# New engine step lists, POOL divisions as tensor_scalar, and q/k/v weights earlier in the DMA queue

## What was changed

The four lists of steps are new orders of the same steps, with 5 steps `warm` added to PE's; the number of warm-up matmuls ahead of the list goes from 12 to 19. ACT now makes the high part of the first q/k weights ahead of the high part of x, and the normalisation of batch 1 on DVE moves behind its first masks. The division on POOL is a `tensor_scalar` with the reciprocal as a scalar column in place of a `tensor_tensor` with the reciprocal broadcast. The loads of the second and third part of the q/k/v weights stand ahead of the first adjacency mask and of x of batch 1. Some waits are added that the new orders need for reused buffers (`k_high`, `n_hi` and `a_hi` get one as `q_high` does). The diff, cut:

```diff
--- before.py
+++ after.py
-WARM_UP = 12
+WARM_UP = 19
...
 PE_ORDER = [
-    ('xT', 0, 0), ('xT', 0, 1), ('qk', 0, 0), ('qk', 0, 2), ('scores', 0, 0), ('scores', 0, 1),
-    ('qk', 0, 3), ('scores', 0, 2), ('scores', 0, 3), ('v', 0, 0), ('scores', 0, 4), ('scores', 0, 5),
-    ('turn', 0, 0), ('v', 0, 1), ('scores', 0, 6), ('scores', 0, 7), ('xT', 1, 0), ('turn', 0, 1),
...
+    ('xT', 0, 0), ('warm', 0, 0), ('warm', 0, 0), ('warm', 0, 0), ('xT', 0, 1), ('warm', 0, 0),
+    ('warm', 0, 0), ('qk', 0, 0), ('qk', 0, 2), ('scores', 0, 0), ('scores', 0, 1), ('qk', 0, 3),
+    ('scores', 0, 2), ('scores', 0, 3), ('v', 0, 0), ('scores', 0, 4), ('turn', 0, 0), ('scores', 0, 5),
...
 ACT_ORDER = [
-    ('x', 0, 0), ('wqkv', 0, 0), ('x', 0, 1), ('wqkv', 0, 1), ('wqkv', 0, 2), ('k', 0, 0),
-    ('q', 0, 0), ('q', 0, 1), ('q', 0, 2), ('wsq', 0, 0), ('k', 0, 1), ('q', 0, 3),
...
+    ('wqkv', 0, 0), ('x', 0, 0), ('x', 0, 1), ('wqkv', 0, 1), ('wqkv', 0, 2), ('k', 0, 0),
+    ('q', 0, 0), ('q', 0, 1), ('k', 0, 1), ('q', 0, 2), ('q', 0, 3), ('exp', 0, 0),
...
 DVE_ORDER = [
     ('stats1', 0, 0), ('stats1', 0, 1), ('normx', 0, 0), ('normx', 0, 1), ('wqkv', 0, 0), ('x', 0, 0),
-    ('x', 0, 1), ('stats1', 1, 0), ('stats1', 1, 1), ('normx', 1, 0), ('wqkv', 0, 1), ('normx', 1, 1),
-    ('k', 0, 0), ('q', 0, 0), ('q', 0, 1), ('wqkv', 0, 2), ('mask', 0, 0), ('mask', 0, 1),
...
+    ('x', 0, 1), ('wqkv', 0, 1), ('wqkv', 0, 2), ('stats1', 1, 0), ('stats1', 1, 1), ('k', 0, 0),
+    ('q', 0, 0), ('q', 0, 1), ('k', 0, 1), ('mask', 0, 0), ('mask', 0, 1), ('normx', 1, 0),
...
 POOL_ORDER = [
-    ('roots1', 0, 0), ('roots1', 0, 1), ('masks', 0, 0), ('roots1', 1, 0), ('roots1', 1, 1), ('wsq', 0, 0),
-    ('masks', 1, 0), ('divide', 0, 0), ('divide', 0, 2), ('divide', 0, 3), ('divide', 0, 4), ('divide', 0, 5),
...
+    ('roots1', 0, 0), ('roots1', 0, 1), ('roots1', 1, 0), ('masks', 0, 0), ('divide', 0, 0), ('fc1', 0, 0),
+    ('roots1', 1, 1), ('divide', 0, 2), ('divide', 0, 3), ('divide', 0, 4), ('divide', 0, 5), ('divide', 0, 6),
...
             load_x(0)
             load_wqkv(0)
+            load_wqkv(1)
+            load_wqkv(2)
             sp.dma_start(adj_words[:, 0], adj_d[0]).then_inc(adj_in[0], 16)
             load_x(1)
-            load_wqkv(1)
-            load_wqkv(2)
...
             def v_products(b, u):
                 ps = take_bank("v", b, u)
+                pe.wait_ge(xT_lo_done, at(2, b, u))
...
-                if j == 0 and c_out == 0:
+                if j == 0:
...
             def x_hi(b, u):
+                if b > 0:
+
+                    act.wait_ge(qk_ready, at(QK, b - 1, QK - 1) - 2)
+                    act.wait_ge(v_ready, at(2, b - 1, u))
                 act.wait_ge(xT_ready, at(2, b, u))
...
+            def head_scored(b, h):
+
+                if b > 0:
+                    act.wait_ge(scores_ready, at(TILES, b - 1, QT * h + QT - 1))
+
             def q_high(b, h):
                 own, _ = head_rows(h)
+                head_scored(b, h)
...
-                G.tensor_tensor(probs[:, i, :], probs[:, i, :], inv_total[:, i:i + 1].broadcast_to([P, TOKENS]),
-                                ALU.mult).then_inc(probs_done["pool"], 1)
+                G.tensor_scalar(probs[:, i, :], probs[:, i, :], inv_total[:, i:i + 1], 1.0,
+                                ALU.mult, ALU.mult).then_inc(probs_done["pool"], 1)
```

More of the change, by code:

```diff
@@ L46 @@
 PE_ORDER = [
-    ('xT', 0, 0), ('xT', 0, 1), ('qk', 0, 0), ('qk', 0, 2), ('scores', 0, 0), ('scores', 0, 1),
-    ('qk', 0, 3), ('scores', 0, 2), ('scores', 0, 3), ('v', 0, 0), ('scores', 0, 4), ('scores', 0, 5),
-    ('turn', 0, 0), ('v', 0, 1), ('scores', 0, 6), ('scores', 0, 7), ('xT', 1, 0), ('turn', 0, 1),
-    ('turn', 0, 2), ('scores', 0, 8), ('scores', 0, 9), ('turn', 0, 3), ('xT', 1, 1), ('turn', 0, 4),
-    ('scores', 0, 10), ('scores', 0, 11), ('shift', 0, 0), ('turn', 0, 5), ('scores', 0, 12), ('values', 0, 0),
@@ L52 @@
[L52 to L61, removed]
@@ L62 @@
-    ('turn', 1, 12), ('values', 1, 2), ('turn', 1, 13), ('fc1', 0, 0), ('fc1', 0, 1), ('turn', 1, 14),
[5 rows of a table removed]
-    ('attn', 1, 0), ('attn', 1, 1), ('next', 0, 0), ('nextb', 0, 0), ('next', 0, 1), ('next', 0, 2),
-    ('nextb', 0, 1), ('nextb', 0, 2), ('fc1', 1, 0), ('next', 0, 3), ('fc1', 1, 1), ('nextb', 0, 3),
[4 rows of a table removed]
-    ('next', 1, 2), ('nextb', 1, 0), ('nextb', 1, 1), ('nextb', 1, 2), ('next', 1, 3), ('nextb', 1, 3),
+    ('xT', 0, 0), ('warm', 0, 0), ('warm', 0, 0), ('warm', 0, 0), ('xT', 0, 1), ('warm', 0, 0),
@@ new lines @@
+    ('warm', 0, 0), ('qk', 0, 0), ('qk', 0, 2), ('scores', 0, 0), ('scores', 0, 1), ('qk', 0, 3),
+    ('scores', 0, 2), ('scores', 0, 3), ('v', 0, 0), ('scores', 0, 4), ('turn', 0, 0), ('scores', 0, 5),
+    ('scores', 0, 6), ('turn', 0, 1), ('scores', 0, 7), ('shift', 0, 0), ('scores', 0, 8), ('turn', 0, 2),
+    ('scores', 0, 9), ('turn', 0, 3), ('v', 0, 1), ('scores', 0, 10), ('scores', 0, 11), ('xT', 1, 0),
+    ('turn', 0, 4), ('xT', 1, 1), ('scores', 0, 12), ('turn', 0, 5), ('values', 0, 0), ('scores', 0, 13),
@@ new lines @@
+    ('turn', 0, 6), ('scores', 0, 14), ('turn', 0, 7), ('qk', 1, 0), ('qk', 1, 1), ('scores', 0, 15),
+    ('turn', 0, 8), ('turn', 0, 9), ('values', 0, 1), ('scores', 1, 0), ('turn', 0, 10), ('scores', 1, 1),
+    ('turn', 0, 11), ('qk', 1, 2), ('scores', 1, 2), ('qk', 1, 3), ('turn', 0, 12), ('scores', 1, 3),
+    ('turn', 0, 13), ('values', 0, 2), ('scores', 1, 4), ('scores', 1, 5), ('turn', 0, 14), ('turn', 0, 15),
+    ('scores', 1, 6), ('scores', 1, 7), ('v', 1, 0), ('values', 0, 3), ('turn', 1, 0), ('turn', 1, 1),
@@ new lines @@
+    ('scores', 1, 8), ('scores', 1, 9), ('v', 1, 1), ('scores', 1, 10), ('turn', 1, 2), ('wo', 0, 0),
+    ('turn', 1, 3), ('wo', 0, 1), ('scores', 1, 11), ('turn', 1, 4), ('turn', 1, 5), ('values', 1, 0),
+    ('turn', 1, 6), ('turn', 1, 7), ('scores', 1, 12), ('scores', 1, 13), ('turn', 1, 8), ('turn', 1, 9),
+    ('values', 1, 1), ('nT', 0, 0), ('nT', 0, 1), ('scores', 1, 14), ('turn', 1, 10), ('yT', 0, 0),
+    ('turn', 1, 11), ('yT', 0, 1), ('scores', 1, 15), ('attn', 0, 0), ('attn', 0, 1), ('values', 1, 2),
[6 rows of a table added]
@@ L75 @@
+    ('attn', 1, 1), ('next', 0, 0), ('nextb', 0, 0), ('next', 0, 1), ('next', 0, 2), ('nextb', 0, 1),
[4 rows of a table added]
+    ('nextb', 0, 3), ('fc2b', 1, 6), ('fc2b', 1, 7), ('next', 1, 0), ('next', 1, 1), ('next', 1, 2),
+    ('nextb', 1, 0), ('nextb', 1, 1), ('nextb', 1, 2), ('next', 1, 3), ('nextb', 1, 3),
 ]
 ACT_ORDER = [
-    ('x', 0, 0), ('wqkv', 0, 0), ('x', 0, 1), ('wqkv', 0, 1), ('wqkv', 0, 2), ('k', 0, 0),
-    ('q', 0, 0), ('q', 0, 1), ('q', 0, 2), ('wsq', 0, 0), ('k', 0, 1), ('q', 0, 3),
-    ('exp', 0, 0), ('k', 0, 2), ('k', 0, 3), ('exp', 0, 1), ('exp', 0, 2), ('exp', 0, 3),
@@ new lines @@
+    ('q', 0, 0), ('q', 0, 1), ('k', 0, 1), ('q', 0, 2), ('q', 0, 3), ('exp', 0, 0),
+    ('k', 0, 2), ('exp', 0, 1), ('k', 0, 3), ('exp', 0, 2), ('split', 0, 0), ('exp', 0, 3),
+    ('exp', 0, 4), ('v', 0, 0), ('split', 0, 1), ('exp', 0, 5), ('exp', 0, 6), ('exp', 0, 7),
+    ('wattn', 0, 0), ('split', 0, 2), ('exp', 0, 8), ('exp', 0, 9), ('split', 0, 3), ('x', 1, 0),
+    ('v', 0, 1), ('split', 0, 4), ('wsq', 0, 0), ('x', 1, 1), ('exp', 0, 10), ('split', 0, 5),
+    ('second', 0, 0), ('exp', 0, 11), ('split', 0, 6), ('exp', 0, 12), ('split', 0, 7), ('q', 1, 0),
@@ new lines @@
+    ('exp', 0, 13), ('k', 1, 0), ('split', 0, 8), ('exp', 0, 14), ('split', 0, 9), ('second', 0, 1),
+    ('q', 1, 1), ('k', 1, 1), ('split', 0, 10), ('exp', 0, 15), ('split', 0, 11), ('exp', 1, 0),
+    ('o', 0, 0), ('q', 1, 2), ('exp', 1, 1), ('split', 0, 12), ('exp', 1, 2), ('split', 0, 13),
+    ('k', 1, 2), ('second', 0, 2), ('split', 0, 14), ('split', 0, 15), ('q', 1, 3), ('k', 1, 3),
+    ('exp', 1, 3), ('exp', 1, 4), ('second', 0, 3), ('split', 1, 0), ('split', 1, 1), ('v', 1, 0),
+    ('o', 0, 1), ('divide', 1, 3), ('exp', 1, 5), ('v', 1, 1), ('exp', 1, 6), ('split', 1, 2),
@@ new lines @@
+    ('exp', 1, 7), ('split', 1, 3), ('exp', 1, 8), ('exp', 1, 9), ('exp', 1, 10), ('split', 1, 4),
+    ('divide', 1, 7), ('split', 1, 5), ('split', 1, 6), ('split', 1, 7), ('divide', 1, 9), ('second', 1, 0),
+    ('wsq', 0, 2), ('divide', 1, 10), ('exp', 1, 11), ('split', 1, 8), ('split', 1, 9), ('n', 0, 0),
+    ('n', 0, 1), ('split', 1, 10), ('second', 1, 1), ('yT', 0, 0), ('split', 1, 11), ('yT', 0, 1),
+    ('exp', 1, 12), ('exp', 1, 13), ('exp', 1, 14), ('a', 0, 0), ('a', 0, 1), ('split', 1, 12),
@@ new lines @@
+    ('o', 1, 0), ('exp', 1, 15), ('split', 1, 13), ('hidden', 0, 0), ('second', 1, 2), ('hidden', 0, 1),
+    ('split', 1, 14), ('split', 1, 15), ('hidden', 0, 2), ('hidden', 0, 3), ('bnext', 0, 0), ('second', 1, 3),
+    ('o', 1, 1), ('hidden', 0, 4), ('hidden', 0, 5), ('hidden', 0, 6), ('hidden', 0, 7), ('n', 1, 0),
+    ('n', 1, 1), ('yT', 1, 0), ('y2', 0, 0), ('yT', 1, 1), ('y2', 0, 1), ('a', 1, 0),
```

(62 more changed lines are left out.)

## The program it belongs to

```python
x = x + gnn(layernorm(x), adj, Wq, Wk, Wv, Wo, bo)
#   softmax(where(adj, q k^T / 8, -max)) v, all heads, then @ Wo + bo
x = x + ffn(layernorm(x), ...)
#   normed = layernorm(xf) * ln_g + ln_b
#   x_attn = normed @ attn_w.T + attn_b + xf
#   h = gelu(tok @ fc1_w[e].T + fc1_b[e]);  y = h @ fc2_w[e].T + fc2_b[e]
#   out = gelu(y @ next_w.T + next_b)
```

## The kernel as it stood

| | before |
|---|---|
| time, median of 3 runs | 153.99 us (153.95 to 154.08) |
| span of the profiled execution, slowest core | 152.0 us (cores: 151.0 to 152.0) |
| PE busy | 140.1 us (92%) |
| DVE busy | 112.5 us (74%) |
| ACT busy | 106.8 us (70%) |
| POOL busy | 71.7 us (47%) |
| mean granted TensorE clock of the slowest core | 0.974 |
| HBM read, written | 5.38 MB, 1.05 MB |

### Profiler output for the unedited kernel

How to read it: one execution, slowest core, us unless ns; L and a number is a source line. 1 busy time by engine, 2 the same in 40 slices (tenths; PEclk the granted TensorE clock), 3 DMA queues, 4 the chain that set the end, 5 groups by cost and what they waited for, 6 DMA issues and landing times.

```text
span 152.0 us, 2368 instructions; the slowest of 8 cores (151.0 to 152.0 us)
## 1 busy us (share of the span) xinstructions
PE 140.1 (92%) x752; PEld 114.0 (75%) x752; DVE 112.5 (74%) x272; ACT 106.8 (70%) x210; POOL 71.7 (47%) x87
## 2 busy tenths in 40 slices
PE   6459899989999999998799999999989999999992
PEld 2139676688888589897588888889868888888891
DVE  5668899999999999999999928283774914621153
ACT  3044999999999999999598699893016558930441
POOL 2438192775999995585817386069640000000000
PEclk9956999999999999999999999999999999999998
DMA  4989144000000360000000000000000000110004
GB/s 113 245 203 254 49 146 137 0 2 0 0 0 0 58 226 0 0 0 0 4 0 0 0 4 0 2 0 0 2 4 0 0 0 35 37 37 0 0 4 169
DMA packets 6510, 6.58 MB, mean 43 GB/s; under 512 B 481, under 2 KB 6242, under 8 KB 6498
## 3 DMA queue, kind: packets, MB, share of 16 engines
q1 hardware_dynamic: 6498, 6.43, 15.2%
HBM read 5.38 MB, written 1.05 MB: 42 GB/s over the span
## 4 chain that ended last, share of the span: by engine, by line
PE 65%; DVE 16%; issue 9%; POOL 4%; ACT 3%; POOLq 1%; DMA 0%; DVEq 0%; ACTq 0%
PE work_ps L435 23%; PE pT_ps L554 8%; PE pT_ps L610 7%; PE o_ps L569 4%; PE o_ps L568 4%; DVE probs L899 4%; PE score_ps L542 4%; PE score_ps L543 3%; PE score_ps L610 3%; PE work_ps L627 2%; PE work_ps L452 2%; DVE pT_lo L811 2%; DVE wqkv_split L811 2%; POOL x_rows L1030 2%; DVE x_rows L938 2%
## 5 line engine op out<-in xcount | busy, mean ns | idle before, releaser
L1047 POOL TENSOR_TENSOR probs<-probs,inv_total 128x512 f32<-128x512 f32 x26 | 26.7, 1040 | 15.2 <-DVE inv_total L907 15.2
L811 DVE TENSOR_TENSOR wqkv_split<-hid,qk 128x512 fp32r<-128x512 f32 x16 | 11.9, 756 | 17.2 <-ACT qk L663 17.2
L700 ACT ACTIVATE probs<-probs,shift 128x512 f32<-128x512 f32 x32 | 23.1, 726 | 0.1
L811 DVE TENSOR_TENSOR pT_lo<-pT_ps,pT_hi 128x512 fp32r<-128x512 f32 x32 | 21.6, 684 | 0.7 <-ACT pT_hi L663 0.5
L899 DVE CUSTOM_DVE_ANT_0 probs<-score_ps,mask 128x512 f32<-128x512 f32 x32 | 21.5, 680 | 0.1
L554 PE MATMUL pT_ps<-ident,probs 128*128 128x128 f32 x128 | 19.1, 275 | 2.1 <-DVE pT_lo L811 1.2
L554 PEld LDWEIGHTS pT_ps<-ident,probs 128*128 128x128 f32 x128 | 14.9, 141 | 6.9 <-POOL probs L1047 1.9
L663 ACT ACTIVATE pT_hi<-pT_ps 128x512 fp32r<-128x512 f32 x32 | 18.8, 597 | 1.8 <-PE pT_ps L554 1.4
L764 ACT ACTIVATE hid<-work_ps,cols 128x512 f32<-128x512 f32 x16 | 11.0, 686 | 7.4 <-PE work_ps L435 7.3
L663 ACT ACTIVATE qk<-work_ps 64x512 fp32r<-64x512 f32 x24 | 14.3, 594 | 1.9 <-PE work_ps L435 1.4
L542 PE MATMUL score_ps<-qk 128*128 128x512 f32 x32 | 14.1, 442 | 1.0 <-DVE qk L811 0.6
(11 more groups left out here) (117 smaller groups left out, 354.9 us busy)
## 6 DMA issues: line engine op xcount, KB each, us to landing
w_raw<-in_w_fc SPq DMA_DIRECT2D x2, 1024.0 KB, 6.8
x_rows<-in_x SPq DMA_DIRECT2D x4, 256.0 KB, 5.8
w_raw<-in_w_qkv SPq DMA_DIRECT2D x3, 256.0 KB, 8.3
hid<-in_w_sq SPq DMA_DIRECT2D x1, 768.0 KB, 8.5
adj_words<-in_adj SPq DMA_DIRECT2D x2, 256.0 KB, 7.5
...
```

The source lines that it names most:

```text
L700: A(probs[:, i, :], probs[:, i, :], ACT.Exp, bias=shift[:, i:i + 1], scale=-1.0, accum_out=total[:, i:i + 1]).then_inc(exp_done, 1)
L811: V.tensor_tensor(dst, src, f32(hi), ALU.subtract).then_inc(done, 1)
L1047: G.tensor_tensor(probs[:, i, :], probs[:, i, :], inv_total[:, i:i + 1].broadcast_to([P, TOKENS]), ALU.mult).then_inc(probs_done["pool"], 1)
```

## A guess before measuring

PE waits for operands at first, DVE paces the attention, PE bounds from about 80 us. Terms -2.8 - 0.5 + 1.6 * 0.5 + 0.5 gave about -2.0 us, taken as -2.6: 151.4 us, range 149.6 to 153.4.

## Timing with the edit

New time over old: 0.9895, so faster.

The kernel after took 153.07 us in the median of 7 executions (151.44 to 154.61), the kernel before 153.95 us (153.31 to 154.16). The ratio is 0.9895, with a 95% interval of 0.9862 to 0.9929; by it the kernel after takes 152.3 us, 1.6 us less. The ratio leaves out the two slow executions of the kernel after, of 154.51 and 154.61 us, in each of which one core alone had a span of 152.8 or 152.9 us and a lower mean granted clock (0.977, 0.974) than the rest. The profiled execution of after took 151.83 us, with a span of 150.1 us on its slowest core.

A forecast was written before the change was run, and what follows sets the result against it.

The forecast's parts named there:

- Its own sum: Whole kernel: -2.8 - 0.5 + 1.6 * 0.5 + 0.5, about -2.0 us.
- may be better kept: After the sum: some of the chain's gain might survive better, so -2.6 us was taken instead of about -2.0.
- the gain at the start: Before the first scores: weights taken first and clock held by warm-up matmuls, together 2.8 us saved.
- the net cost behind it: Behind the start: -0.5 us for the division, +1.6 * 0.5 for batch 1's normalisation, +0.5 for new waits.
- What PE gains early reaches the end, unless DVE gives it back in the middle.: Whole kernel, seen as a relay: PE waits for 17 us, DVE paces the attention, PE is nearly gapless from about 80 us.
- The first weights split ahead of x would save 1.1 us.: At the start: first products wait until 10.98 us; with weights taken first, DVE starts about 1.1 us earlier.
- The warm-up matmuls would hold the clock, which saves 1.7 us.: First 18 passes on PE, 8 to 12 us: 3.86 us at clock 0.50 would become 2.1 us, 1.7 us saved.
- way to a slower kernel: DVE at batch 1's statistics before k and q low parts, PE stalls in attention: 155.0 us; chance of slower 0.11.
- The short division is worth 0.8 us at most, 0.5 us in the sum.: POOL's 26 divisions, 1040 to 617 ns each: fewer PE stalls, DVE slowed less; 0.8 us at most, 0.5 summed.
- The normalisations of batch 1 cost 0.8 us, the new waits 0.5 us.: Four 0.4 us DVE instructions move where DVE is full, half hidden (1.6 * 0.5); reordered lists lose perhaps 0.5 us.

## Afterwards

### Why the prediction was right, and which of its terms were not

The main cause of the measured gain is the earlier first scores. Their mean start went from 17.3 to 15.5 us, 1.8 us, and the time from there to the end of a core went from 134.3 to 133.8 us. Together that is 2.3 us per core, of which 1.6 us reached the time. The clearest evidence is the kernel after without its added warm-up matmuls: its first scores came 1.2 us later, the time behind them stayed the same, and it took 0.4% less than the kernel before (0.1% to 0.8%) where the kernel after takes 1.05% less (0.7% to 1.4%). No part alone brings it: the kernel before with the new head alone (the added warm-up matmuls and the new order of the loads and of the first steps) took 0.6% more than before, with the short division alone 0.4% less with an interval that reaches zero, and the kernel after with the old division put back took 1.1% more than before, with the old head put back 0.8% more.

The prediction of 151.4 us (149.6 to 153.4) held: by the ratio the kernel takes 152.3 us. The median of all seven executions, 153.07 us, also lies in the range, near its upper end. The forecast was 0.9 us too hopeful, and its terms were off in both directions. Its own sum came to a gain of 2.0 us, which would be 152.0 us; the 0.6 us added to it, since some of the gain "may be better kept", came from no row, and without them the miss is 0.3 us. That the sum comes so close is in part luck: it put the gain at the start 1.0 us too high and the net cost behind it 1.3 us too high, and it had nothing for the 0.7 us that did not reach the time.

- *"What PE gains early reaches the end, unless DVE gives it back in the middle."* Right, and both halves were seen. In the kernel before the time from the first scores to the end is equal on all cores within 0.15 us, whatever their start. With the new head in the old lists the first scores came 1.2 us earlier, and the time behind them grew by 1.9 us, since DVE did the four normalisations of batch 1 among its first masks.
- *The first weights split ahead of x would save 1.1 us.* Too large. I read the first products' start from the slowest core of the kernel before (10.98 us). Over the cores it was 9.8 to 11.0 us, 10.4 in the mean, and 9.9 us in the kernel after. With all reordering of loads and splits but without the added warm-up, the first scores came 0.6 us earlier than in the kernel before.
- *The warm-up matmuls would hold the clock, which saves 1.7 us.* Right in kind, too large: without the added warm-up the first scores of the kernel after come 1.2 us later, at a granted clock of 0.50 to 0.84 from 8 to 12 us. The sum assumed that the copies and splits behind the products follow them at once. In the kernel after (core 0) DVE was at the statistics of batch 1 until 14.2 us and took the low part of k only then, though ACT had begun on the products at 12.1 us. The prediction had named this order of DVE's steps in its way to a slower kernel, but its sum held no term for it. Nor are the two terms independent: the added warm-up in the old order moved the mean start by nothing (five cores began their scores at 16.7 to 17.0 us, three at 17.6 to 18.8 us, with weights that landed late).
- *The short division is worth 0.8 us at most, 0.5 us in the sum.* This step failed, as it was put: its value was sought in fewer stalls of the old pattern. Alone it left the time from the first scores to the end at 134.3 us. Yet the new lists need it: with the old, longer division in them POOL is full (19.69 of 20 us busy from 40 to 60 us on the slowest core), the load of the fc2 weights starts at 58.1 to 59.1 in place of 56.1 to 57.1 us, and the time from the first scores to the end is 2.6 us longer. In the kernel before that load starts at 49.1 to 50.0 us; the new lists have moved it close to where it is needed, and on the slowest core of the kernel after its 7.46 us stand in the chain of waits that ended last.
- *The normalisations of batch 1 cost 0.8 us, the new waits 0.5 us.* The time behind the first scores fell by 0.5 us in all, so these costs were covered. Only two of the four normalisations stand among the first masks in the kernel after, and they take 0.73 us; with the head in the old lists all four stood together and took up to 2.5 us, since POOL made its masks at the same time. Moving those masks away won 0.7 us.
- *What the prediction did not have:* the time is that of the slowest core, and the new lists spread the cores. In the kernel before DVE's own first division took 0.48 us on every core. In the kernel after it can meet a POOL instruction: in the profiled execution it took 0.61 to 1.00 us on three cores, and these had 134.0 to 134.5 us from the first scores to the end, against 133.6 to 133.7 us on the other five. On the slowest of the three the late fc2 weights stand in the chain as well, so its 0.8 us are not the division's alone; with the added warm-up left out, the one core with a stretched division (1.43 us) had 134.6 us against 133.7 to 133.8 us.
- The same meeting can cost more. With the old head put back into the kernel after, the division took 1.43 to 1.53 us on four cores, PE waited up to 1.4 us for it, and these cores had 135.2 to 138.0 us; on two of them PE's granted clock was then 0.50 for 3.4 and for 6.8 us. Two of the five executions of the kernel after behind the 152.3 us, of 153.07 and 153.12 us, have cores with spans of 151.1 to 151.4 us at a mean clock of 0.987 to 0.989, where the others have at most 150.6 us. An estimate from this clock is 3 to 4 us at the lower level, as on the core with 3.4 us. The two longest executions have one core each at 0.974 to 0.977, by the same estimate 7 to 8 us. That it was this meeting that took the clock down there is likely but not shown, as these executions were not profiled. It would explain why 2.3 us per core became 1.6 us.

Open is which of the reorderings behind 16 us carry the last 0.5 us; none was tried alone, as the lists depend on each other. Not tried either is a POOL list that keeps its subtraction away from DVE's division.
